# Routed expert stage: transposing DMAs in place of TensorE transposes, two adding DMAs in flight, 256 spare output rows

**Trace summary.** One profiled execution on the slowest core, in us unless ns is written; L12 is line 12 of the kernel. 1 busy time (PEld: TensorE's weight loads), 2 busy tenths in 40 slices (PEclk: granted clock), 3 DMA queues, 4 the chain that ended last, 5 costly groups with the idle time before them and its releaser, 6 DMA issues. The chain is left out here.

```text
span 1162.4 us, 25872 instructions
## 1 busy us (share of the span) xinstructions
PE 1035.5 (89%) x9194; PEld 699.8 (60%) x9194; DVE 608.5 (52%) x1101; ACT 605.7 (52%) x996; POOL 504.5 (43%) x450
## 2 busy tenths in 40 slices
PE   3989999998999875799999709999999999999993
PEld 2445666555555543677777407677676767667671
DVE  6749989898897773474444302333333333333331
ACT  3367887877887663454444304444444444444440
POOL 4245666565665452245656731232333233333332
PEclk9989999999999996799999959999999999999997
DMA  9003332333332230769999832545545454554533
GB/s 327 10 1 119 109 113 99 111 108 101 119 108 93 91 109 37 267 222 340 365 347 370 335 128 74 106 89 104 97 90 103 87 102 84 111 97 92 103 66 45
DMA packets 73280, 159.19 MB, mean 137 GB/s; under 512 B 9043, under 2 KB 9558, under 8 KB 73046
## 3 DMA queue, kind: packets, MB, share of 16 engines
q1 hardware_dynamic: 51456, 106.36, 26.4%
q0 software_dynamic: 20032, 50.25, 20.1%
q10 hardware_dynamic: 1686, 1.09, 0.3%
HBM read 90.39 MB, written 67.28 MB: 136 GB/s over the span
## 5 line engine op out<-in xcount | busy, mean ns | idle before, releaser
L331 PE MATMUL psum<-arena 128*128 128x256 f16 (+2 forms) x3576 | 594.4, 325 | 0.2
L331 PEld LDWEIGHTS psum<-arena 128*128 (+1 forms) x3576 | 347.1, 98 | 214.0 <-issue 9.5
L1468 POOL DMA_INDIRECT out<-arena x78 | 126.3, 1620 | 312.3 <-DMA out<-arena 205.2
L323 PE MATMUL psum<-small,arena 128*128 128x128 f16 x2160 | 155.7, 224 | 96.1 <-DMA arena<-sorted_rows 36.6
L323 PEld LDWEIGHTS psum<-small,arena 128*128 128x128 f16 x2160 | 131.1, 100 | 120.8 <-DMA arena<-sorted_rows 37.1
L1486 DVE CAST arena<-arena 128x512 f16<-128x512 f32 x78 | 34.1, 437 | 203.1 <-ACT arena L1430 203.1
L1500 DVE SCALAR_TENSOR_TENSOR arena<-psum,arena 128x512 f32<-128x512 f32 x78 | 58.6, 751 | 133.1 <-PE psum L331 97.9
L1443 ACT ACTIVATE arena<-arena 128x512 f32 x78 | 56.1, 721 | 137.5 <-DVE arena L1500 137.5
L1430 ACT ACTIVATE arena<-psum,small 128x256 f32<-128x256 f32 x156 | 65.5, 471 | 108.6 <-PE psum L331 108.6
L557 POOL TENSOR_TENSOR arena<-arena 128x1024 f16<-128x1024 f32 x32 | 68.1, 2129 | 98.3 <-ACT arena L459 98.3
L1420 ACT ACTIVATE arena<-psum 128x1024 f16<-128x1024 f16 x78 | 75.6, 1029 | 43.0 <-PE psum L323 43.0
(11 more groups left out here) (162 smaller groups left out, 1227.3 us busy)
## 6 DMA issues: line engine op xcount, KB each, us to landing
arena<-sorted_rows SPq DMA_DIRECT2D x39, 536.0 KB, 4.8
arena<-in_ffn_w SPq DMA_DIRECT2D x72, 256.0 KB, 3.4
xrows<-arena SPq DMA_DIRECT2D x32, 512.0 KB, 2.6
arena<-xrows SPq DMA_DIRECT2D x64, 256.0 KB, 5.7
arena<-in_x SPq DMA_DIRECT2D x57, 256.0 KB, 3.3
arena<-xrows POOLq DMA_DIRECT2D x32, 256.0 KB
out<-arena SPq DMA_DIRECT2D x32, 256.0 KB, 4.6
arena<-in_down_b SPq DMA_DIRECT2D x1, 2304.0 KB, 12.6
```

The costliest lines, as they stand in the source:

```text
L323: last = eng.transpose(dst[:, h, k, :], src_hi_lo[:, h, k * P:(k + 1) * P], ident)
L331: last = eng.matmul(dst, lhs(a, k), rhs(c, k), start=(n == 0), stop=(n == 3 * KB - 1))
L1468: pool.indirect_dma_start(out=out[:, :], out_offset=bass.IndirectOffsetOnAxis(ap=slot_meta[:, n % NMETA, u, 0:1].bitcast(U32), axis=0), in ...
```

**Timings so far.**

| what | before |
|---|---|
| median of 3 runs (lowest, highest) | 1169.01 us (1163.14, 1170.37) |
| the profiled execution: own time, span | 1164.06 us, 1162.4 us |
| busy over the span: PE, DVE, ACT, POOL | 89%, 52%, 52%, 43% |
| from 880 to 920 us: PE busy, granted clock, share of DMA, GB/s | 40.00 of 40 us, 1.00, 0.49, 92 |
| load of a slot, 536 KB: median from issue to landing | 4.8 us |

**Computes.**

```python
x = x + xcond(layernorm(x), ctx, ...)            # 4 x 1024 tokens, D = 512
n = layernorm(x)
shared = silu(n @ sh_up_w + sh_up_b) @ sh_down_w + sh_down_b
topk_w, topk_i = top_k(softmax(n @ gate_w.T), 2)
comb = one_hot(topk_i, 8) weighted with topk_w / sum(topk_w)
ye = silu(n @ up_w[e] + up_b[e]) @ down_w[e] + down_b[e]      # each expert e, hidden 512
out = x + shared + sum_e comb[:, e] * ye[e]
```

**Change tried.** The slot is no longer loaded and turned on TensorE: SyncE issues one transposing DMA (512 KB) from `sorted_rows` straight into `sT`, and a small DMA for the meta data. TensorE's transposes, ScalarE's copies from PSUM and GpSimd's copy of the meta data are gone. `sout` has two buffers for each half of a slot; the first adding DMA of a slot waits for both of the slot before, the second for none. The padding writes to 256 spare rows: the even tiles are scattered first, then GpSimd waits until they have landed, moves the index in the zero row by 128 and scatters the odd ones.

```diff
+                            for i in range(2 * t, min(2 * t + 2, PADS)):
+                                if i == PADS // 2:
+                                    pool.wait_ge(pads_scattered, 16 * (PADS // 2))
+                                    pool.iota(zero_row[:, D:D + 1].bitcast(I32), pattern=[[0, 1]], base=TOKENS + P,
+                                              channel_multiplier=1).then_inc(second_trash, 1)
+                                    pool.wait_ge(second_trash, 1)
+                                pad = PAD_ORDER[i]
...
 # SyncE, slot n
-                    if n >= NSLOT:
-                        sp.wait_ge(slot_turned, 2 * (n - NSLOT) + 2)
-                        sp.wait_ge(meta_kept, n - NSLOT + 1)
-                    sp.dma_start(slots[:, n % NSLOT, :, :],
-                                 sorted_rows[n * SB:(n + 1) * SB, :].rearrange("(u p) c -> p u c", u=2)
-                                 ).then_inc(row_landed[n % NSLOT], 16)
+                    if n >= 2:
+                        sp.wait_ge(sup_done, 2 * (n - 2) + 2)
+                    sp.dma_start_transpose(sT[:, n % 2].rearrange("p h k t -> p (h k) t"),
+                                           sorted_16[n * SB:(n + 1) * SB, 0:2 * D]).then_inc(sT_landed[n % 2], 16)
+                    if n >= NMETA:
+                        sp.wait_ge(added, 16 * (2 * (n - NMETA) + 2))
+                    sp.dma_start(slot_meta[:, n % NMETA, :, :],
+                                 sorted_rows[n * SB:(n + 1) * SB, D:ROW].rearrange("(u p) c -> p u c", u=2)
+                                 ).then_inc(meta_landed[n % NMETA], 16)
 # ScalarE
-                    if n + 2 < SLOTS:
-                        turned_out(n + 2)
 # GpSimd
-                        if 2 * n + u > 0:
-                            pool.wait_ge(added, 16 * (2 * n + u))
+                        if u == 0 and n >= 1:
+                            pool.wait_ge(added, 32 * n)
...
-                    if n + 2 < SLOTS:
-                        keep_meta(n + 2)
 # VectorE
-                        if n >= 1:
-                            dve.wait_ge(added, 16 * (2 * (n - 1) + u + 1))
-                        dve.scalar_tensor_tensor(out=sout[:, u, :], in0=sdown_ps[u],
+                        if n >= 2:
+                            dve.wait_ge(added, 32 * (n - 1))
+                        dve.scalar_tensor_tensor(out=sout[:, n % 2, u, :], in0=sdown_ps[u],
 # TensorE
-                    pe.wait_ge(sT_ready, 2 * n + 2)
+                    pe.wait_ge(sT_landed[n % 2], 16 * (n // 2 + 1))
...
-                    if n + 2 < SLOTS:
-                        turn(n + 2)
```

More of the change, by code:

```diff
@@ L187, in build_program @@
         downb = ffn(PLACES * D).rearrange("p (e n) -> p e n", e=PLACES)
-        NROW, NSLOT, NMETA = 3, 2, 4
+        NROW, NMETA = 3, 4
         RBUF = ROW + TOPK
@@ L193, in routed @@
             return cut(arena, "routed", words, dt)
-        slots = routed(NSLOT * 2 * ROW).rearrange("p (i u n) -> p i u n", i=NSLOT, u=2)
         slot_meta = routed(NMETA * 2 * META).rearrange("p (i u n) -> p i u n", i=NMETA, u=2)
@@ L200, in build_program @@
         shl = routed(2 * KB * SB, F16).rearrange("p (i h k t) -> p i h k t", i=2, h=2, k=KB)
-        sout = routed(2 * D).rearrange("p (i n) -> p i n", i=2)
+        sout = routed(4 * D).rearrange("p (i u n) -> p i u n", i=2, u=2)
         assert cuts["routed"] <= ARENA, cuts["routed"]
@@ L241, in build_program @@
         down_ps = [psum[:, 4 + i, :] for i in range(2)]
-        sturn_ps = [psum[:, 0 + u, :].bitcast(F16).rearrange("p (h k t) -> p h k t", h=2, k=KB) for u in range(2)]
         sup_ps = [psum[:, 2 + 2 * i:4 + 2 * i, :].rearrange("p a (m t) -> p a m t", m=2) for i in range(2)]
@@ L394, in _ @@
                 sp.wait_ge(xrow_stored[1], 16 * TILES // 2)
-                sp.wait_ge(trash_zeroed, 16)
+                sp.wait_ge(trash_zeroed, 32)
             @block.scalar
@@ L423, in _ @@
                 act.wait_ge(consts_ready, 5)
-                act.dma_start(out[TOKENS:TOKENS + P, :], zero_row[:, 0:D]).then_inc(trash_zeroed, 16)
+                for u in range(2):
+                    act.dma_start(out[TOKENS + u * P:TOKENS + (u + 1) * P, :], zero_row[:, 0:D]
+                                  ).then_inc(trash_zeroed, 16)
                 act.wait_ge(first_mv, FIRST)
@@ L942, in build_program @@
             sem("softmax_exp"), sem("routed"))
-        pads_placed, pads_scattered = sem("pads_placed"), sem("pads_scattered")
+        pads_placed, pads_scattered, second_trash = sem("pads_placed"), sem("pads_scattered"), sem("second_trash")
+        PAD_ORDER = [*range(0, PADS, 2), *range(1, PADS, 2)]
+        assert PADS % 2 == 0
         route_step, downb_loaded = sem("route_step"), sem("downb_loaded")
@@ L1183, in body @@
                             pool.wait_ge(pads_placed, 1)
-                            for pad in range(2 * t, min(2 * t + 2, PADS)):
+                            for i in range(2 * t, min(2 * t + 2, PADS)):
[5 more added lines that the diff above has]
+                                pad = PAD_ORDER[i]
                                 pool.indirect_dma_start(
@@ L1384, in _ @@
                 bodies(pe, NBODY2, body)
[L1389 to L1394, removed]
+        sT_landed = s2("sT_landed")
+        meta_landed = [sem(f"meta_landed{i}") for i in range(NMETA)]
+        sup_done, ssilu_done, shi_done, shid_split = (
+            sem("sup_done"), sem("ssilu_done"), sem("shi_done"), sem("shid_split"))
+        sdown_done, sy_done, bias_weighted, added = (
+            sem("sdown_done"), sem("sy_done"), sem("bias_weighted"), sem("added"))
+        sorted_16 = sorted_rows.bitcast(F16)
         with nc.Block() as block:
@@ L1434, in _ @@
                 place = place_of(act, 0)
-                turned_out(0)
-                turned_out(1)
                 silu(0, place)
                 for n in range(SLOTS):
-                    act.wait_ge(meta_kept, n + 1)
+                    act.wait_ge(meta_landed[n % NMETA], 16 * (n // NMETA + 1))
                     for u in range(2):
@@ L1471, in _ @@
                                                                  axis=0),
-                            in_=sout[:, u, :], in_offset=None, compute_op=ALU.add).then_inc(added, 16)
-                    if n + 2 < SLOTS:
-                        keep_meta(n + 2)
+                            in_=sout[:, n % 2, u, :], in_offset=None, compute_op=ALU.add).then_inc(added, 16)
                 pool.wait_ge(added, 16 * 2 * SLOTS)
@@ L1536, in down @@
                                        .rearrange("p o n -> p (o n)")).then_inc(sdown_done, 1)
-                turn(0)
-                turn(1)
                 place = place_of(pe, 0)
@@ L1591 @@
     args = [nc.dram_tensor(f"in_{k}", arrays[f"in_{k}"].shape, F32, kind="ExternalInput").ap() for k in INPUTS]
-    out = nc.dram_tensor("out", (TOKENS + P, D), F32, kind="ExternalOutput").ap()
+    out = nc.dram_tensor("out", (TOKENS + 2 * P, D), F32, kind="ExternalOutput").ap()
     build_program(nc, *args, out)
```

**Outcome.** The kernel now needs 3.5% less time.

| what | before | after |
|---|---|---|
| median (lowest to highest), 4 runs each | 1166.08 us (1163.04 to 1170.37) | 1125.76 us (1123.02 to 1127.47) |
| ratio of the times, 95% interval | | 0.9649 (0.9606 to 0.9693) |
| span of the profiled execution | 1162.4 us | 1125.9 us |

A forecast was written before the change was run, and what follows sets the result against it. The prediction took TensorE to limit the routed block, products plus a turn per slot. It summed 1169 - 36 (loop) - 9 (end) + 5 (seam) = 1129 us, range 1113 to 1190 us.

The forecast's parts named there:

- That the turns were on the path and would give their time back: Routed block's loop: a slot falls from 11.31 us to about 10.4 us, 37 turns give back 33 to 39, say 36 us.
- fit about a slot: GpSimd in the routed block: two serial adds fill about a slot and would stand in the way; two in flight fit.
- The end: Kernel's end: with two adds in flight the last add starts some 2 us behind the products, giving about 9 us.
- The seam: Before the routed block: GpSimd's wait for seven padding tiles lies on the path, 5 us lost; turns ahead count nothing.
- The risk that was named: Routed block's loads: transposing DMA moves 512 KB no faster than once in 13 us, 39 x 1.7 us more, about 1226 us.

**Why the prediction was right.**

Predicted were 1129 us (1113 to 1190); measured were 1125.76 us, 0.9649 of the time before (0.9606 to 0.9693). The main cause: the routed block had two limits near each other, TensorE's products with a turn in each slot (11.31 us) and a chain of two adding DMAs, one after the other (11.83 us with the turns taken away alone), and the change takes both away at once. Then the products alone set the slot, 10.42 us, with TensorE busy 40.00 of 40 us.

- That the turns were on the path and would give their time back: right. Each slot fell from 11.31 to 10.42 us, 0.89 us, as the gap between two slots' products had said. Over 37 turns that is 32.9 us; from the first product to the last it was 439.84 us and is 409.25 us, 30.6 us less, where 36 were forecast. The forecast took the middle between that gap and the turns' own busy time, 39 us in the loop, part of which had been hidden behind the products. The other 2.3 us went to the clock: the first half of the block's first up product now starts on a TensorE that has idled for 42 us, and runs 5.4 us at a granted clock of 0.50; behind the two turns, which had run at 0.50 themselves, it had taken 3.1 us at 0.92. With ten extra matmuls in the place of those turns it took 2.9 us.
- That serial adds "fit about a slot" and would have stood in the way: right, and much stronger than it was put. With the turns gone but the adds serial the kernel took 1189.03 us, 1.0171 of the kernel before (1.0122 to 1.022); with the adds in flight and the turns still on TensorE 1161.6 us, 0.996 (0.9939 to 0.998), with the old slot of 11.31 us. So neither part is a gain of its own: +23 us, -4 us, and -40 us together. The adds in flight are the condition for the gain, and not only an extra at the end. Why serial adds got slower without the turns, from 5.65 to 5.92 us apart, stays open: a plain load in place of the transposing DMA (5.87 us) and more buffers for the meta data (5.82 us) hardly changed it.
- The end: forecast 9 us, measured 7.4 us. From the last product to the span's end it was 19.9 us and is 12.5 us. By the code the last slot's adds wait until those of the slot before have landed; the last one starts 3.2 us behind the products and not 2.
- The seam: forecast +5 us for a new wait of GpSimd, for the first padding tiles, on the path; measured +1.45 us at the first product. The block's first load came 3.1 us later; the first transposing DMA landed 5.9 us after its issue against 3.6 us for the plain load, and the two turns ahead of the loop, about 4 us, were gone. GpSimd idled 2.1 us in that wait. That it lies on the path is not shown: with the wait moved behind later scatters GpSimd did not idle there, but its last scatter came at 685.92 us, no sooner than the 685.65 us with it, and the time of 1123.56 us is not told apart from 1125.76.
- The risk that was named, a transposing DMA that moves a slot's rows no faster than once in 13 us: it didn't come about, and was far off. It lands in 4.1 us (median); with a plain DMA of the same bytes in its place, the rows unturned, the kernel took 1125.34 us, and with two of them in each slot 1127.82 us, at a share of DMA of 0.9. The 1226 us that the forecast gave for it (1169 + 66 - 9) leave out the 5 us that its own sum counts at the seam, and lie outside its range, whose upper end of 1190 us belongs to no case that the forecast prices.

By spans the terms are +1.45 - 30.6 - 7.4 = -36.5 us. By medians the kernels differ by 40.3 us, as the execution profiled before lies at the lower end of its kernel's times (1164.06 us) and the one after at the upper end (1127.47 us). That the forecast of 40 us less meets the 40.3 us of the medians so closely is luck: the gains in the loop and at the end were put 7 us too high together, the loss at the seam 3.5 us too high, and the executions that were read differ by 3.8 us less than the medians.

Each 512 KB that a second transposing DMA added raised the share of DMA by 0.22 to 0.23 of a slot of 10.42 us, some 2.3 us of all 16 engines, or about 220 GB/s as an estimate. The Trainium skill, "DMA: Bandwidth & Descriptors", section "Latency and other measured facts", gives 261 GB/s for a transposing DMA whose middle dimension isn't contiguous, measured on one kernel; the estimate here, for rows of 2 KB with 96 bytes between them, is somewhat under that. For the clock, the Trainium skill, "TensorE: Matmul & The Clock Gate", section "What's actually happening", says that an idle TensorE falls to 1.2 GHz and comes back to 2.4 GHz by being busy; the trace agrees, with a granted clock of 0.50 behind 42 us of idleness, and also behind 8.5 us of it in the kernel with 155 extra matmuls ahead of the block.

**What to carry to other kernels.**

Where a group's idle time is split between two releasers (GpSimd's adds in the kernel before: 205 us for the add before, 99 us for the products), both limits may be of nearly one length, and a change to one alone gives nothing or loses: lift both, and measure each alone to know. A serial chain's step is to be read from the middle of the loop, beside the loads, and not from the kernel's end (5.3 us there, 5.65 in the loop); and where another limit sets the pace, even that is too low (5.92 us once the turns were gone). And look at the seam between blocks: of 42 us of an idle TensorE 18 were GpSimd's issues of padding, and writing the padding beforehand, during the attention, brought the kernel to 1111.8 us, 0.9536 of the kernel before.

**What was not expected of the hardware.**

- DMA engines busy 0.89 to 0.92 of the time fed TensorE without a gap: two transposing DMAs and two adds in each slot cost 2 us in 1126, within the spread.
- Serial adds were 5.65 us apart with the turns on TensorE and 5.82 to 5.92 us without them, with a plain load as with a transposing one, and about 5.3 us apart at the kernel's end. With two in flight no such delay showed in the time: slots started 10.42 us apart. Why single adds come late stays open.
- 21 MB of padding rows written in the first quarter of the attention went with a shared block that ended at 670.28 us instead of 661.94; TensorE lost 3.3 us of busy time from 100 to 200 us. With the same bytes over three quarters of the attention it ended at 665.59 and 662.58 us in two kernels, within the 658.9 to 666.6 us of the profiles without them.
